# Layer 1 gradient: mean correction ahead of the product with the second sum, and a plain final subtraction

**Trace summary.** The page is one execution under the profiler, slowest core; times in us unless marked ns, Lnnn a source line. Parts: engine busy times, 40 slices in busy tenths (PEclk is TensorE's granted clock), DMA queues, the critical chain, the costliest instruction groups (busy, mean ns, idle before and its releaser), DMA issues.

```text
span 998.7 us, 27045 instructions
## 1 busy us (share of the span) xinstructions
PE 935.8 (94%) x10914; PEld 711.8 (71%) x10914; DVE 793.1 (79%) x1953; ACT 658.9 (66%) x1246; POOL 332.4 (33%) x434
## 2 busy tenths in 40 slices
PE   6789899999999999899999999899999999999995
PEld 4566566686787776677777786688777786777773
DVE  3855549978988779997889869987888957888973
ACT  2363345788666576798766586699766566787772
POOL 1970002233341422234331331223441333455451
PEclk9689979999999999999999999999999988999998
DMA  9000010000000010000000010000000000000000
GB/s 327 16 2 1 1 43 2 2 2 2 2 1 3 12 44 1 2 2 2 2 13 1 12 44 1 2 2 2 3 12 2 12 12 12 1 4 12 2 2 21
DMA packets 15831, 16.03 MB, mean 16 GB/s; under 512 B 2013, under 2 KB 14301, under 8 KB 15325
## 3 DMA queue, kind: packets, MB, share of 16 engines
q1 hardware_dynamic: 15709, 14.31, 4.8%
HBM read 10.12 MB, written 2.10 MB: 12 GB/s over the span
## 4 chain that ended last, share of the span: by engine, by line
PE 64%; DVE 23%; ACT 5%; issue 3%; POOL 3%; DMA 1%; ACTq 0%; SPq 0%; DVEq 0%; POOLq 0%
PE ps L532 8%; PE ps L593 5%; PE ps L576 4%; PE ps L599 4%; PE ps L525 4%; PE ps L617 4%; PE ps L587 4%; PE ps L514 3%; PE ps L481 3%; PE ps L472 3%; PE ps L507 3%; DVE tmp L1122 2%; DVE tmp L1127 2%; DVE gbase L1128 2%; PE ps L398 2%
## 5 line engine op out<-in xcount | busy, mean ns | idle before, releaser
L1323 POOL TENSOR_TENSOR gbase<-zhat,gamma 128x512 f32<-128x512 f32 x64 | 81.6, 1275 | 320.7 <-DVE scl L1116 313.2
L1331 POOL TENSOR_TENSOR zq_sqq<-zq_sqq,qinv 128x512 f32<-128x512 f32 x64 | 67.9, 1062 | 260.3 <-DVE qinv L1139 254.0
L593 PEld LDWEIGHTS ps<-grad,k_sc 64*65 64x65 f32 x2048 | 67.9, 138 | 24.4 <-issue 22.4
L779 ACT COPY w_sb<-ps 65x1024 f32<-65x1024 f32 x66 | 66.4, 1006 | 24.3 <-PE ps L593 20.6
L532 PEld LDWEIGHTS ps<-w_sb,keys 65*64 65x64 f32 x2048 | 66.1, 139 | 20.6 <-issue 11.6
L593 PE MATMUL ps<-grad,k_sc 64*65 64x64 f32 x2048 | 75.9, 224 | 3.1 <-DVE grad L1133 2.8
L532 PE MATMUL ps<-w_sb,keys 65*64 65x64 f32 x2048 | 73.6, 225 | 5.2 <-ACT keys L787 3.6
L532 PEld LDWEIGHTS ps<-w_sb,queries 65*64 65x64 f32 x2048 | 65.1, 138 | 15.8 <-issue 7.9
L532 PE MATMUL ps<-w_sb,queries 65*64 65x64 f32 x2048 | 72.6, 224 | 3.2 <-DVE feats L1006 1.2
L599 PEld LDWEIGHTS ps<-h,pack_ttt 128*128 128x128 f32 x512 | 65.6, 198 | 12.4 <-issue 6.6
L599 PE MATMUL ps<-h,pack_ttt 128*128 128x128 f32 x512 | 72.1, 287 | 1.0 <-DVE feats L1006 0.7
(11 more groups left out here) (244 smaller groups left out, 2348.2 us busy)
## 6 DMA issues: line engine op xcount, KB each, us to landing
x<-in_x SPq DMA_DIRECT2D x8, 256.0 KB, 3.0
xc<-x SPq DMA_DIRECT2D x16, 128.0 KB, 2.4
out_x<-xc SPq DMA_DIRECT2D x16, 128.0 KB, 2.4
pack_ttt<-in_ttt SPq DMA_DIRECT2D x1, 1216.0 KB
keys<-in_gam_bet_rows SPq DMA_DIRECT2D x1, 1024.0 KB
w_sb<-in_compose SPq DMA_DIRECT2D x1, 1024.0 KB, 9.3
zq_sqq<-in_wmod SPq DMA_DIRECT2D x1, 768.0 KB, 5.6
pack_expert<-in_expert SPq DMA_DIRECT2D x1, 680.0 KB, 15.9
```

The source lines that it names most:

```text
L593: last = mm(bank[2 * f + c][0:C, h * HD:(h + 1) * HD], k_sc[64 * c:64 * c + 64, HH * f + h, :], grad[64 * c:64 * c + 64, h, :], start=Fals ...
L779: nc.scalar.copy(w_sb[:, f, :, :, :].rearrange("p b h d -> p (b h d)"), ps[0:C, 2 * f:2 * f + 2, :].rearrange("p a c -> p (a c)")).then_in ...
L1323: P.tensor_tensor(gbase[:, cols], zhat[:, cols], gamma2[:, cols], ALU.mult).then_inc(S["g_hat"], 1)
L1331: P.tensor_tensor(heads(zq_hat[:, cols]), heads(zq_hat[:, cols]), per_head(qinv[:, hs]), ALU.mult).then_inc(S["zq_ready"], 1)
```

**Old kernel.**

- median of 3 runs: 992.15 us (991.66 to 992.48)
- the profiled execution's own time: 1000.52 us
- its span, first to last instruction: 998.7 us
- mean granted TensorE clock, share of full speed: 0.965
- PE matmul busy: 935.8 us, 94% of the span
- PE weight load busy: 711.8 us, 71%
- DVE busy: 793.1 us, 79%
- ACT busy: 658.9 us, 66%
- POOL busy: 332.4 us, 33%

**Task.**

```python
def step(carry, inp):
    W, bb = carry
    xq_c, xk_c, xv_c = inp
    lr = sigmoid(einsum('bhkc,hcd->bhkd', xk_c, theta) + tb)
    eta = token_eta * (BASE_LR * lr / HD)
    Z1 = xk_c @ W + bb
    mu = Z1.mean(-1, keepdims=True)
    std = sqrt(Z1.var(-1, keepdims=True) + EPS)
    x_hat = (Z1 - mu) / std
    y = g * x_hat + be
    grad_output = y - (xv_c - xk_c)
    gxh = grad_output * g
    grad_x = (HD * gxh - gxh.sum(-1) - x_hat * (gxh * x_hat).sum(-1)) / (HD * std)
    dW = einsum('bhkc,bhkd->bhcd', eta * xk_c, grad_x)
    db = (eta * grad_x).sum(-2, keepdims=True)
    Wn, bn = (W - dW, bb - db)
    Zq = xq_c @ Wn + bn
    ...                      # normalised, scaled, shifted: the chunk's output
```

**Change tried.** Only step `c` on DVE changes. The mean correction (the scalar_tensor_tensor) is done right after the second sum is issued, in place in `gbase`, and needs only the first sum. The product with the second sum comes behind it. The last instruction, which writes `grad`, is then a plain tensor_tensor subtraction. There are four instructions before and four after.

```diff
@@ -1123,14 +1123,15 @@
                     half_way[1] = go_on(V.tensor_reduce(c12[:, f, 0, :], heads(gbase[:, cols]), AX, ALU.add))
                 elif what == "c":
                     settled(half_way[0])
-                    link(V.tensor_reduce(c12[:, f, 1, :], heads(tmp[:, :]), AX, ALU.add))
+                    summed = go_on(V.tensor_reduce(c12[:, f, 1, :], heads(tmp[:, :]), AX, ALU.add))
+                    settled(half_way[1])
+                    V.scalar_tensor_tensor(heads(gbase[:, cols]), per_head(c12[:, f, 0, :]), -1.0 / HD, heads(gbase[:, cols]), ALU.mult, ALU.add).then_inc(S["grad_base"], 1)
+                    settled(summed)
                     link(V.tensor_tensor(heads(tmp[:, :]), heads(zhat[:, cols]), per_head(c12[:, f, 1, :]), ALU.mult))
-                    V.tensor_tensor(gbase[:, cols], gbase[:, cols], tmp[:, :], ALU.subtract).then_inc(S["grad_base"], 1)
-                    settled(half_way[1])
                     dve.wait_ge(S["grad_base"], g + 1)
                     if g:
                         dve.wait_ge(S["dw_done"], g)
-                    V.scalar_tensor_tensor(grad[:, :, :], per_head(c12[:, f, 0, :]), -1.0 / HD, heads(gbase[:, cols]), ALU.mult, ALU.add).then_inc(S["grad_ready"], 1)
+                    V.tensor_tensor(grad[:, :, :], heads(gbase[:, cols]), heads(tmp[:, :]), ALU.subtract).then_inc(S["grad_ready"], 1)
```

**Forecast.** PE bounds most of the kernel (64% of the chain), but DVE's step c holds the last pair and seven short stretches: 3.8 + 1.3 = 5.1 us, 992.15 to 987.0 us, range 984.5 to 990.7.

**After the run.** Faster: a run takes 0.53% less time than it did.

The changed kernel takes 989.86 us (median of 17 runs, 981.33 to 994.97), the kernel before on the same chips 995.09 us (17 runs, 990.29 to 1001.19). The ratio is 0.9947, 95% interval 0.9925 to 0.9970: 5.3 us faster, 3.0 to 7.5. The forecast was 5.1 us and 987.0 us, and 989.86 lies in the range of 984.5 to 990.7; the 2.9 us between are those by which the kernel before lies higher over 17 runs than over the first 3.

A forecast was written before the change was run, and what follows sets the result against it.

The forecast's parts named there:

- the price of a wait: Step c on DVE: start-to-start pitches 0.60 without a wait, 0.70 to 0.78 with; sum 2.82 to 2.55, saving 0.27 us per slot.
- The open term, the last wait: Wait ahead of step c's final subtraction: pitch 0.73 us, or 0.78, which would cut the saving per slot to 0.22.
- the gain would be nil: Rival that waits cost nothing, by the skill's flush rule: step c still takes 2.82 us, total 992.1 us; chance 0.07.
- The last pair in full, 3.8 us: Last pair, where DVE's loop stands on the chain: 14 slots times 0.27 us, paid in full if PE, ACT and POOL follow.
- 0.27 fits: Last pair: ACT's squares L815 end 0.50 us ahead of DVE's L1111, so ACT leaves room for the 0.27 us.
- PE has room in the slot too: Last pair: PE's weight load was idle 0.76 us before taking grad, so PE can follow the shorter slot.
- PE takes over: Rival in the last pair: PE limits it, a third of its sum is gained, 1.6 us in all, 990.5 us; chance 0.13.
- Pairs 0 to 2, 1.3 us of at most 2.56: Seven short stretches of chain off PE between 145 and 842 us: worth 0 to 2.56 us, middle 1.3 taken.
- the seven stretches: Short chain stretches holding step c ten times, each worth at most PE's idle time at its end and 0.27 us per c.
- the other 40 slots: 0: Slots beside PE work on which the chain runs: the saving only makes DVE wait longer, worth 0.
- POOL: Rival: the instruction brought forward collides with POOL's L1331, 14 slots each 0.19 us slower, 994.8 us; chance 0.04. L1331 expected clear by 0.07.

The follow-up runs named there:

- All_waits: Changed kernel with the hidden waits made real: mean correction waits for the second sum, product for the mean correction; 998.88 us, ratio 1.0021 to the kernel before.
- plus_again: Kernel before with one small extra DVE instruction (second sum multiplied by one) in step c of the last pair, run once for a profile; 999.18 us.
- before_relief: Kernel before with 7 of 8 matmul groups of the last pair's output product left out on PE; 998.65 us, ratio 1.0013.
- after_relief: Changed kernel with 7 of 8 matmul groups of the last pair's output product left out on PE; 987.78 us, ratio 0.9899 to the kernel before.
- first_pairs: Kernel before with the new order of step c only in pairs 0 to 2, the old one in the last pair; 991.10 us, ratio 0.9954.
- last_pair: Kernel before with the new order of step c only in the last pair, the old one in pairs 0 to 2; 994.98 us, ratio 0.9986.
- minus_first: Changed kernel without the mean correction in pairs 0 to 2, full step c in the last pair; 991.75 us, ratio 0.9929 to the kernel before.

**Why the prediction was right, and where it was not.**

**The direction and the price of a wait: right.** Forecast pitches 0.60, 0.61, 0.73, 0.61; measured 0.59, 0.60, 0.72, 0.60. The open term, the last wait, came out at the lower of its two values. All_waits shows that these waits are the cause. The Trainium skill ("VectorE: DVE Perf Modes", the DRAIN you can't avoid) measured no cost of a semaphore between chained copies, and by that the gain would be nil. For the instructions here the same rows contradict it: two pairs of instructions of the same kinds take 1.49 us with waits (0.77 + 0.72) and 1.19 without. The same section also says that a next instruction that isn't held starts earlier, which the prediction left out and which the 0.08 us of overlap agree with.

**The last pair in full, 3.8 us: wrong in size.** Mark 51 to 64 gave 1.9 us for 13 slots. The first half of the step holds: DVE paced these slots before (plus_again, before_relief). The half that failed is that ACT and PE follow: "0.27 fits" and "PE has room in the slot too". The first was read from the slot at 912 us, where the squares had ended 0.50 us ahead of L1111; in the slot at 893.52 they had ended 893.52 - 893.27 = 0.25 us ahead, less than the 0.27 that had to fit. The saving also adds up from slot to slot, so that room for one slot is not enough unless PE itself keeps the shorter pace. The second was read from 0.76 us in which PE's weight load was idle ahead of `grad`. PE itself was not idle then; the row of its matmuls there is

```profile
919.73 1.02 PE L576 MATMUL ps<-pack_ttt,h 128*128 128x512 f32 x2
```

and by it PE was busy until 920.75 (a modelled end), when the weight load had begun at 920.68. Nor does a chain without PE say how close PE was, since it shows only who came last; the busy 61.69 of 63 us in the earlier trace rows, which I set aside as a modelled figure, was the better sign. This was the rival "PE takes over", and in the last pair it is what happened, at half the gain and not at a third, with 1.2 us on PE's side (after_relief) and most of the other 0.8 on POOL's. From mark 49 to 51 another 2.0 us went (19.29 against 17.26), but the kernel before has a fall of the clock there and the changed kernel has none, and first_pairs has 19.11 and last_pair 18.02, both with a fall. Of kernels without a fall there, plus_again has 18.27, or 17.85 without its two added instructions, 0.6 above the changed kernel; before_relief and after_relief have 19.15 and 18.82, 0.3 apart. So some 0.3 to 0.6 us look like the change's, and the rest like the clock's.

**Pairs 0 to 2, 1.3 us of at most 2.56: too small.** The marks give 2.8 to 4.0 us, the timed split 4.6 (1.4 to 7.8). Two steps were mis-sized. I halved the seven stretches for what might come next; the rows show them paid more or less in full. And "the other 40 slots: 0" is wrong, since 37 to 49 gained 0.48 with no slot of it on the chain, and 29 to 37 gained 0.6 to 0.9 where the chain offered 0.54. It is a matter of tenths at single places, and minus_first shows that it ends there.

So the total came out right, 5.1 against 5.3 us, because two errors of about 2 us cancel. That is luck. The sum of the measured parts is 1.9 + 3.4 = 5.3, and some 0.3 to 0.6 more from mark 49 to 51.

**POOL: right on L1331, wrong on the rest.** In the changed kernel L1128 lasts 1.27 us in four slots, where L1127 lasted 1.15 in four before:

```profile
227.32 1.04 POOL L1332 TENSOR_TENSOR zq_sqq<-zq_sqq,qinv 128x512 f32<-128x512 f32 x1 [2.43 <-DVE qinv L1140]
...
227.64 1.27 DVE L1128 SCALAR_TENSOR_TENSOR gbase<-c,gbase 128x512 f32<-128x512 f32 x1
```

It takes up 1.19 us to the next start in both kernels, so that these four slots gain nothing at this place. L1331 in the last pair, which I had worked out, did stay clear. But POOL's output step, L1344, was left out of the prediction, and in the last pair's slots that have it the instruction brought forward costs more than the old one did: some 0.7 us over the four slots of the relieved kernels. The rows give an estimate of the price. What was left of POOL's record when DVE's instruction started was 0.60 us in the earlier trace rows, 0.72 in the row above, and 0.30 and 0.41 in the slot of the relieved kernels; DVE's instruction was longer by 0.46, 0.59, 0.16 and 0.28, each time what was left less 0.13 or 0.14. An instruction that is brought forward into POOL's thus pays back what it is earlier, and these slots gain less or nothing. The collision is thus a part of the loss, though by far not the 0.27 us in each of the 14 slots that would have made the kernel slower.

**What to carry to other kernels.**

On an engine whose instructions wait for their own predecessors, look for one that needs an older result and put it between producer and consumer: each wait covered in this way gave 0.11 to 0.18 us here (0.70 or 0.77 to 0.59, 0.72 to 0.60), with as many instructions. An instruction brought forward can run into another engine's; look at what starts beside its new place. What such a saving is worth can't be taken from the chain that ended last, since that names who paced and not how far behind the next engine is; take work away from the next engine and from the pacing one, in both kernels, and compare a fixed pair of marks, slot by slot. Room read from one slot doesn't hold for all of them; read the tightest. And check in the rows what an experiment really spares: leaving out an instruction of 0.6 us spared 0.4, since a wait came back. When a total agrees with its forecast, check the parts by place: here both were off by about 2 us in opposite directions.

**What was not expected of the hardware.**

PE's granted clock falls in short stretches whose number and place change from execution to execution, with the same code. From mark 37 to 49, kernel before and then last_pair, which has the same instructions in these slots (columns: stretch, busy us of PE, PEld, DVE, ACT and POOL, granted clock, DMA share, GB/s):

```profile
656.96:829.37 172.41, 170.69 (x2035) 132.58 (x2036) 140.80 (x344) 122.29 (x231) 57.23 (x70) 0.96 0.03 8
```

```profile
654.45:823.03 168.58, 166.40 (x2048) 129.25 (x2049) 140.88 (x344) 123.30 (x232) 57.69 (x70) 1.00 0.03 8
```

172.41 against 168.58 us: 3.8 us, where the whole change gave 5.3. Within it, of the kernel before:

```profile
816.00:822.00 6.00, 5.23 (x46) 4.26 (x44) 1.74 (x4) 2.71 (x6) 0.00 (x0) 0.52 0.01 3
822.00:828.00 6.00, 6.00 (x25) 4.00 (x22) 2.83 (x6) 3.92 (x7) 2.41 (x3) 0.63 0.19 45
```

A share of 0.52 means that the engine ran almost wholly at the lower of its two levels, 1.2 GHz instead of 2.4. At that level the share is 0.50, so that the two rows together hold (0.48 + 0.37) x 6 / 0.50 = 10.2 us of it. PE was busy for 5.23 of the first 6 us, DVE for 1.74. The start differs more still: the first mark is at 150.67 us in one profile of the changed kernel and at 141.87 in the other, with a mean granted clock of 0.91 and 0.95 over the first 150 us:

```profile
0.00:150.00 150.00, 124.71 (x831) 86.56 (x831) 84.31 (x279) 62.80 (x112) 48.30 (x85) 0.91 0.19 65
```

```profile
0.00:150.00 150.00, 124.67 (x906) 87.90 (x907) 90.50 (x297) 67.04 (x121) 51.48 (x88) 0.95 0.19 65
```

Against this, the 13 slots from mark 51 to 64, in which the clock stays at 1.00, take 112.61, 112.64 and 112.62 us in three kernels with the old form there, and 110.68 twice in the changed one; where the pair is entered otherwise (last_pair 111.13, minus_first 111.24) the new form differs by half a microsecond. A difference of 2 us was therefore plain there, and hardly to be told from the times. What decides where the clock falls stays open; whether the change alters it (from 17 to 23 all six profiles with the new form had a fall, and three of five with the old pace) I could not separate from chance.
